# A three-stage transformer block in one launch: a step order of its own for each engine, found by a search, shorter steps, a program without a loop, and the next tile's K and Q projections among this tile's softmax

**Profiler page.** The page is one execution under the profiler, slowest core; times in us unless marked ns, Lnnn a source line. Parts: engine busy times, 40 slices in busy tenths (PEclk is TensorE's granted clock), DMA queues, the critical chain, the costliest instruction groups (busy, mean ns, idle before and its releaser), DMA issues.

```text
span 1128.7 us, 17837 instructions
## 1 busy us (share of the span) xinstructions
PE 1030.5 (91%) x5606; PEld 756.6 (67%) x5606; DVE 805.7 (71%) x1863; ACT 417.6 (37%) x1250; POOL 272.4 (24%) x293
## 2 busy tenths in 40 slices
PE   6667999899999999999999999999999999998998
PEld 5465667667676767767676776767667676766666
DVE  4486876849687695968769587786958777694632
ACT  1324342514335352532525244252524425252321
POOL 0103131222313122231312214131221313122221
PEclk9888999999999999999999999999999999999999
DMA  9330000000000000000000000000000000000000
GB/s 353 152 131 4 18 1 26 1 25 0 0 23 0 23 0 23 0 0 23 0 23 0 23 0 0 23 0 23 0 19 4 0 23 0 10 0 2 6 5 6
DMA packets 13254, 27.42 MB, mean 24 GB/s; under 512 B 3425, under 2 KB 9761, under 8 KB 12577
## 3 DMA queue, kind: packets, MB, share of 16 engines
q1 hardware_dynamic: 13216, 26.94, 6.8%
HBM read 24.84 MB, written 2.10 MB: 24 GB/s over the span
## 4 chain that ended last, share of the span: by engine, by line
PE 46%; DVE 32%; issue 13%; ACT 7%; DVEq 1%; POOL 1%; DMA 0%; ACTq 0%; SPq 0%; POOLq 0%
DVE q_rotary L1200 11%; PE ps_y L795 9%; DVE conv L1302 7%; PE ps_g L772 7%; PE ps_u L772 6%; PE ps L669 5%; ACT probs L893 3%; PE ps L660 3%; DVE gu L1373 3%; PE ps L743 2%; PE ps_t L785 2%; DVE probs L1216 2%; PE ps L611 2%; PE ps L728 2%; PE ps L635 1%
## 5 line engine op out<-in xcount | busy, mean ns | idle before, releaser
L1050 POOL TENSOR_TENSOR h<-gu,e_w 128x384 f32<-128x384 f32 x128 | 107.4, 839 | 494.3 <-DVE gu L1377 494.3
L772 PE MATMUL ps_g<-w_sb,xnT 128*128 128x384 f32 x480 | 183.2, 505 | 16.2 <-DVE gu L1377 15.2
L795 PE MATMUL ps_y<-w_sb,hT 128*128 128x256 f32 x768 | 188.7, 386 | 0.6 <-ACT hT L977 0.6
L772 PE MATMUL ps_u<-v_sb,xnT 128*128 128x384 f32 x480 | 174.4, 486 | 0.0
L795 PEld LDWEIGHTS ps_y<-w_sb,hT 128*128 128x128 f32 x768 | 141.9, 192 | 25.2 <-ACT hT L977 0.8
L970 ACT ACTIVATE g_th<-ps_g 128x384 f32<-128x384 f32 x120 | 58.2, 485 | 242.3 <-PE ps_u L772 242.3
L1200 DVE TENSOR_TENSOR q_rotary<-ps,c_sb 32x512 f32<-32x512 f32 (+1 forms) x192 | 133.0, 693 | 9.6 <-ACT qT L884 4.1
L772 PEld LDWEIGHTS ps_u<-v_sb,xnT 128*128 128x128 f32 x480 | 91.5, 191 | 64.1 <-issue 1.1
L772 PEld LDWEIGHTS ps_g<-w_sb,xnT 128*128 128x128 f32 x480 | 85.5, 195 | 69.9 <-DVE gu L1377 32.4
L1373 DVE SCALAR_TENSOR_TENSOR gu<-g_th,ps_g 128x384 f32<-128x384 f32 x120 | 66.0, 550 | 88.6 <-ACT g_th L970 88.2
L1302 DVE SCALAR_TENSOR_TENSOR conv<-xpad,p_sb,conv 128x128 f32<-128x128 f32 x240 | 120.4, 569 | 0.1
(11 more groups left out here) (158 smaller groups left out, 1472.4 us busy)
## 6 DMA issues: line engine op xcount, KB each, us to landing
w_sb<-w SPq DMA_DIRECT2D x2, 3072.0 KB, 18.6
ctx_sb<-ctxT SPq DMA_DIRECT2D x16, 256.0 KB, 2.7
v_sb<-v SPq DMA_DIRECT2D x1, 3072.0 KB, 19.0
x_in<-xt SPq DMA_DIRECT2D x16, 128.0 KB, 2.1
x_res<-xt SPq DMA_DIRECT2D x16, 128.0 KB, 2.0
w_sb<-w_o SPq DMA_DIRECT2D x1, 2048.0 KB, 9.4
out<-x SPq DMA_DIRECT2D x16, 128.0 KB, 1.7
win_sb<-w_in SPq DMA_DIRECT2D x1, 1160.0 KB, 11.8
```

Source lines behind the costliest of these rows:

```text
L772: ins = mm(bank[:, 0:GW], xnT[:, 2, c, :], w[:, c, g * GW:(g + 1) * GW], start=(c == 0), stop=(c == DC - 1))
L795: ins = mm(ps_y[:, 0:D], hT[:, g % 2, c, :], w2_sb[:, g * GC + c, :], start=(g == 0 and c == 0), stop=(g == G - 1 and c == GC - 1))
L1050: gp.tensor_tensor(h[:, g % 2, :].rearrange("p (e f) -> p e f", e=EG), gu[:, g % 2, :].rearrange("p (e f) -> p e f", e=EG), e_w[:, g * EG: ...
```

**Old kernel.**

- time, median of 3: 1134.48 us (1130.11 to 1134.72)
- profiled execution: its time, its span: 1130.91 us, 1128.7 us
- TensorE matmul busy: 1030.5 us, 91% of the span
- TensorE weight loads busy: 756.6 us, 67%
- VectorE busy: 805.7 us, 71%
- ScalarE busy: 417.6 us, 37%
- GpSimd busy: 272.4 us, 24%
- chain that ended last: PE 46%, DVE 32%, issue 13%, ACT 7%
- moved through DMA: 27.42 MB

**Task.**

```python
# x [32,64,256], ctx [32,1601,256], seg_id [32,64] in 0..127
def _L0_xattn_ref(q, kv, seg_id, ...):          # 16 heads, latent widths 64 (keys) and 96 (queries), rotary 64
    kv_c = kv @ W_kvc
    q_c = q @ W_dq
    q_nope, q_rope = q_c @ W_uq, _rope(q_c @ W_qr)
    k_nope, v, k_rope = kv_c @ W_uk, kv_c @ W_uv, _rope(kv_c @ W_kr)
    scores = (q_nope . k_nope + q_rope . k_rope) * scale
    good = (k_ids <= qs) & (k_ids >= qs - LOOKBACK)          # LOOKBACK = 8
    attn = softmax(where(good, scores, NEG))
    return (attn . v).reshape(b, lq, H * HD) @ W_o

def _L0_attn_ref(x, ...):                       # 8 heads of 64, state 64, 4 convolution taps
    z, xBC, dt = split(x @ W_in); dt = softplus(dt + dt_bias)
    xBC = silu(conv_b + sum(xp[:, k:k + T, :] * conv_w[:, k] for k in range(4)))
    h = h * dA_t + dt_t B_t x_t;  y_t = h . C_t   # a scan over the 64 tokens
    y = (y + D * xh) * silu(z)
    y = y * rsqrt(mean(y * y) + eps) * norm_w
    return y @ W_out

def _L0_ffn_ref(x, ...):                        # 32 experts of width 96, top 8 of softmax(x @ wg.T), renormalised
    h = silu(x @ w1[e]) * (x @ v1[e])
    return sum over the kept e of weight_e * (h @ w2[e])

x = x + _L0_xattn_ref(_layernorm(x), ctx_2048, seg_id, ...)
x = x + _L0_attn_ref(_layernorm(x), ...)
x = x + _L0_ffn_ref(_layernorm(x), ...)
```

**Change tried.** Each engine gets its own list of steps (ORDERS), each step with a lag: in turn n a step of lag d works on tile n-d. The steps are finer: the query projection is four steps for two, the gate and the up product of an expert group are separate, softmax, masking, transposes, the three layer norms and the 15 convolution taps are single steps. Attention is spread over two turns: the K and Q projections of the next tile (lag 0 on TensorE) lie in the turn that does the softmax of this one (lag 1); scan and experts follow at lags 2 and 3. For that k_sb and x1 hold two tiles. The loop is gone, and all turns are written out for each engine. The mask is computed on GpSimd instead of VectorE, the copy of the attention output moves from VectorE to ScalarE, the additions of epsilon from VectorE to GpSimd, and the last tiles' experts no longer take the attention's two banks as a second pair.

```diff
-ORDER = ["kv", "trm", "lg", "trb", "qc", "gu0", "kt", "qup0", "bc", "gu1", "tr0", "qup1", "xp", "gu2", "dn0",
-         "tr1", "z", "gu3", "tr2", "conv0", "sc0", "dn1", "tr3", "sc1", "rc0", "conv1", "conv2", "gu4", "rc1", "dn2",
-         "decay", "pt0", "conv3", "cth", "dn3", "gu5", "tr4", "pt1", "xh", "dn4", "gu6", "pv", "tr5", "scan", "ln1",
-         "gu7", "tr6", "scanT", "dn5", "so", "ln3", "tr7", "wide", "ao", "dn6", "ln2", "dn7", "moe_out"]
-
...
+ORDERS = {
+    "tensor": "xp:2 up1:3 tr0:3 ga2:3 z:2 up2:3 s0:1 ga3:3 tr1:3 dn0:3 s1:1 tr2:3 up3:3 dn1:3 kv:0 tra:0 ga4:3 "
+              "dn2:3 qc:0 up4:3 tr3:3 ga5:3 dec:2 kt:0 up5:3 tr4:3 ga6:3 pt00:1 dn3:3 pt01:1 xh:2 pt10:1 gr:2 up6:3 "
+              "dn4:3 pt11:1 tr5:3 pv0:1 ga7:3 scan:2 up7:3 pv1:1 tr6:3 yT:2 dn5:3 so:2 w_pe:1 tr7:3 q0:0 ao:1 trm:2 "
+              "dn6:3 q1:0 lg:2 dn7:3 ga0:2 q2:0 trb:1 up0:2 q3:0 ga1:2 bc:1",
+    "scalar": "a_q0:3 a_h7:6 a_xT2:5 a_q1:3 a_gt0:5 a_ge:5 a_q2:3 a_xT1:4 a_gt1:5 a_q3:3 a_pbc:4 a_h0:5 a_pxp:4 "
+              "a_dte:4 a_gt2:5 a_t0:4 a_t1:4 a_t2:4 a_t3:4 a_h1:5 a_e00:3 a_gt3:5 a_e01:3 a_xT0:2 a_h2:5 a_klat:2 "
+              "a_t4:4 a_gt4:5 a_e10:3 a_e11:3 a_qc:2 a_h3:5 a_gt5:5 a_zth:4 a_kT:2 a_cth:4 a_p00:3 a_dec:4 a_h4:5 "
+              "a_gt6:5 a_p01:3 a_xh:4 a_p10:3 a_p11:3 a_o0:3 a_h5:5 a_gt7:5 a_o1:3 a_yT:4 a_sq:4 a_h6:5 w_act:3",
+    "gpsimd": "p_din:4 p_w3:5 p_w4:5 p_mk:2 p_n0:3 p_n1:3 p_w5:5 p_xd:4 p_xs:4 p_w6:5 p_keep:5 p_w7:5 p_r3:4 p_r4:4 "
+              "p_r2:3 p_w0:4 p_r1:1 p_w1:4 p_w2:4",
+    "vector": "d_l2a:4 d_qa0:3 d_lgc:5 d_l2b:4 d_q1:3 d_lg0:5 d_qa1:3 d_gs0:5 d_q2:3 d_out:6 d_gp0:5 d_qa2:3 "
+              "d_lg1:5 d_gs1:5 d_dt0:4 d_q3:3 d_gp1:5 d_qa3:3 d_c10:4 d_gs2:5 d_c20:4 d_l1a:2 d_c30:4 d_c11:4 "
+              "d_c21:4 d_gp2:5 d_mk0:3 d_c12:4 d_mx0:3 d_dt1:4 d_mk1:3 d_gs3:5 d_l1b:2 d_dt2:4 d_mx1:3 d_gp3:5 "
+              "d_rot:2 d_c13:4 d_gs4:5 d_c22:4 d_c31:4 d_gp4:5 d_c14:4 d_c23:4 d_c32:4 d_rc0:3 d_c24:4 d_c33:4 "
+              "d_rc1:3 d_c34:4 d_gs5:5 d_gp5:5 d_zs:4 d_silu:4 d_gs6:5 d_gp6:5 d_gm:4 d_sw:4 d_y1:4 d_y2:4 d_gs7:5 "
+              "d_gp7:5 d_x2:4 d_l3a:4 w_dve:3 d_l3b:4 d_q0:2 d_x1:3",
+}
 
 
...
+        x1 = sb("x1", [P, 2, D])
         x2 = sb("x2", [P, D])
         x2_res = sb("x2_res", [P, D])
...
+        k_sb = sb("k_sb", [KEYS, 2, NB, KVC + R])
         k_cos = sb("k_cos", [KEYS, NB, R])
         k_sin = sb("k_sin", [KEYS, NB, R])
...
 
-        def turns(eng, run):
-
-
-            run(0, True, False, False)
-            run(1, True, True, False)
-            run(2, True, True, True)
-            with eng.Fori(3, T - 1) as n:
-                run(n, True, True, True)
-            run(T - 1, True, True, True)
-            run(T, False, True, True)
-            run(T + 1, False, False, True)
-
-        def run_order(steps, n, attn, scan, moe):
-            order = (FIRST_ORDER if not moe else ORDER if attn else CLOSING_ORDER if scan else LAST_ORDER)
-            for name in order:
-                chain, fn = steps.get(name, (None, None))
-                if fn is None:
-                    continue
-                if chain == "a" and attn:
-                    fn(n)
-                if chain == "s" and scan:
-                    fn(n - 1)
-                if chain == "m" and moe:
-                    fn(n - 2)
-                if chain == "next" and not (isinstance(n, int) and n + 1 >= T):
-                    fn(n + 1)
+        def run_order(engine, steps):
+
+            order = [(name, int(lag)) for name, lag in (step.split(":") for step in ORDERS[engine].split())]
+            for n in range(T + max(lag for _, lag in order)):
+                for name, lag in order:
+                    if 0 <= n - lag < T:
+                        steps[name](n - lag)
 
         def read_flag(eng):
...
-
-        def attention_over(t):
-
-            return isinstance(t, int) and t >= T - 2
-
-        def gate_up_banks(t, g):
-            return (ps[:, 0, :], ps[:, 1, :]) if attention_over(t) and g % 2 else (ps_g, ps_u)
-
 
         value_banks = (ps_g, ps_u, ps_t, ps_y)
         VB = len(value_banks)
...
-            with sp.Fori(2, T - 1) as n:
-                load(n + 1)
-                store(n - 2)
-            store(T - 3)
-            store(T - 2)
-            store(T - 1)
+            load(3)
+            for n in range(4, T):
+                store(n - 4)
+                load(n)
...
             def kv(t):
-                reuse(pe, x1_ready, t)
+                reuse(pe, masked, t * NB)
...
-            def q_up(pair):
-                def run(t):
-                    for n in (2 * pair, 2 * pair + 1):
-                        if n == 0:
-                            pe.wait_ge(qc_copied, t + 1)
-                        elif n == 1:
-                            pe.wait_ge(kt_copied, t + 1)
-                        else:
-                            pe.wait_ge(q_parts, t * 12 + 3 * (n - 1))
-                        for hh in range(HG):
-                            ins = mm(ps[:, 1 - n % 2, hh * P:(hh + 1) * P], wq_sb[:, HG * n + hh, :], qcT[:],
-                                     start=True, stop=True)
-                        ins.then_inc(qup_done, 1)
+            def q_up(n):
+                def run(t):
+                    if n == 0:
+                        reuse(pe, o_copied, t * NB)
+                        pe.wait_ge(qc_copied, t + 1)
+                    elif n == 1:
+                        reuse(pe, x1_ready, t)
+                        pe.wait_ge(kt_copied, t + 1)
+                    else:
+                        pe.wait_ge(q_parts, t * 12 + 3 * (n - 1))
+                    for hh in range(HG):
+                        ins = mm(ps[:, 1 - n % 2, hh * P:(hh + 1) * P], wq_sb[:, HG * n + hh, :], qcT[:],
+                                 start=True, stop=True)
+                    ins.then_inc(qup_done, 1)
...
-            def p_transpose(b):
-                def run(t):
+            def p_transpose(b, half):
+                def run(t):
+                    pe.wait_ge(prob_done, t * NB + b + 1)
                     if b == 0:
                         pe.wait_ge(masked, t * NB + 2)
+                        if t + 1 < T:
+                            pe.wait_ge(qc_copied if half else kt_copied, t + 2)
                     else:
-                        pe.wait_ge(pt_copied, t * 4 + 2)
-                    pe.wait_ge(prob_done, t * NB + b + 1)
-                    for half in range(2):
-                        for j in range(4):
-                            ins = nc.tensor.transpose(ps[:, half, j * P:(j + 1) * P], probs[:, b, 4 * half + j, :],
-                                                      ident)
-                        ins.then_inc(pt_done, 1)
-                return run
-
-            def pv(t):
-                pe.wait_ge(pt_copied, t * 4 + 4)
-                for b in range(NB):
+                        pe.wait_ge(pt_copied, t * 4 + half + 1)
+                    for j in range(4):
+                        ins = nc.tensor.transpose(ps[:, half, j * P:(j + 1) * P], probs[:, b, 4 * half + j, :], ident)
+                    ins.then_inc(pt_done, 1)
+                return run
+
+            def pv(b):
+                def run(t):
+                    pe.wait_ge(pt_copied, t * 4 + 3 + b)
                     for e in range(2):
-                        ins = mm(ps[e * KVC:(e + 1) * KVC, b, :], k_sb[:, b, 0:KVC], pT[:, b, e, :, :],
+                        ins = mm(ps[e * KVC:(e + 1) * KVC, b, :], k_sb[:, t % 2, b, 0:KVC], pT[:, b, e, :, :],
                                  start=True, stop=True)
                     ins.then_inc(pv_done, 1)
+                return run
...
-            def gate_up(g):
+            def gate(g):
                 def run(t):
                     if g == 0:
                         pe.wait_ge(lg_copied, t + 1)
-                    elif not attention_over(t):
-                        pe.wait_ge(gu_prod, t * G + g)
-                    elif g == 1:
-                        pe.wait_ge(x1_ready, T)
-                        pe.wait_ge(gu_prod, t * G)
                     else:
-                        pe.wait_ge(gu_prod, t * G + g - 1)
-                    for w, bank in zip((w1_sb, v1_sb), gate_up_banks(t, g)):
-                        for c in range(DC):
-                            ins = mm(bank[:, 0:GW], xnT[:, 2, c, :], w[:, c, g * GW:(g + 1) * GW],
-                                     start=(c == 0), stop=(c == DC - 1))
-                    ins.then_inc(gu_done, 1)
+                        pe.wait_ge(gsilu_done, t * G + g)
+                    for c in range(DC):
+                        ins = mm(ps_g[:, 0:GW], xnT[:, 2, c, :], w1_sb[:, c, g * GW:(g + 1) * GW],
+                                 start=(c == 0), stop=(c == DC - 1))
+                    ins.then_inc(gate_done, 1)
+                return run
+
+            def up(g):
+                def run(t):
+                    reuse(pe, gu_prod, t * G + g)
```

(188 more changed lines are left out.)

199 lines of the change are left out of this document (90 added, 109 removed).

**Predicted.** The prediction took TensorE to bound the kernel and summed 1134.5 - 37 (full turns) - 4 (first turns) + 17 (branch code) + 5 (extra lag) to about 1116 us, range 1088 to 1138.

**Effect.** The edit saved 5.0% of the run time.

The changed kernel takes 1076.63 us, median of 4 runs (1076.05 to 1077.02), against 1134.36 us before: a ratio of 0.9499, 95% interval 0.948 to 0.9519. It is faster by 57.7 us. Its profiled execution has a span of 1074.6 us against 1128.7 us.

What follows compares the result with a forecast made beforehand.

Steps and rivals of the forecast that it cites:

- TensorE bounds the kernel and an order can win only its idle time and its slow clock: Twelve full turns: TensorE busy 750.44 of 796.00 us; a new order can win 45.6 us idle and 6 us of clock.
- two thirds of this would come back, 37 of 52 us,: Full turns: removing waits such as the convolution's 1.53 us wins 37 us of 52 us of idle time and slow clock.
- the program written out would pay 17 us net at the branch over the long-context code: Branch ahead of the attention output: fresh code costs about 2 us a full turn, 22 us more, charged as 17 us.
- the first turns gain 4 us: First turns, with 26 us of TensorE idle time: the new order wins 4 us of it.
- one more turn of lag costs 5 us: Both ends of the pipeline: emptier turns and the loss of the second pair of expert banks cost 5 us.
- The rival, that GpSimd's added mask work slows VectorE,: With fetch stalls on VectorE and ScalarE, full turns stay 66 us, the extra turn costs 15: 1150 us; slower 0.15.

**Why the prediction was wrong in size.**

It forecast 1116 us (1088 to 1138), and the kernel took 1076.6 us. The direction was right; two terms were mis-sized and one had the wrong sign.

**The main cause.** The gain is the order in which each engine meets its steps, the lags and the placement of the next tile's projections included. With the new fine steps, the written-out program and the moved work, but in the coarse order of before, the kernel took 1149.3 us; with the new lists it took 1076.6 us. In a full turn TensorE's idle time fell from about 3.6 us to 0.5 us (65.60 us with 61.99 us of matmul work before, 61.82 us with 61.28 us after).

**That TensorE bounds the kernel and an order can win only its idle time and its slow clock** was right. Between the attention outputs of tiles 3 and 14 the kernel before spent 728.01 us with TensorE busy 688.41 us, the changed one 685.74 us with 674.91 us.

**That two thirds of this would come back, 37 of 52 us,** is the step that was mis-sized most. The 52 us were the twelve full turns' idle time, 45.6 us, and 6 us for the slow clock. Eleven of these turns, between the two outputs just named, became 42.3 us shorter in the changed kernel, what the branch costs there included; without the long-context branch they take 680.10 us, 47.9 us less than before, which for twelve turns is 52 us. That this equals the count is partly luck. TensorE's idle time in them fell from 39.6 us to 6.0 us, not to nothing, and its busy time by 14.3 us, more than the 6 us of clock. The kernel before ran slow behind the wait for the convolution in four of the twelve turns; in one of them two products took 2.11 and 2.64 us for 1.46 us each, so the four make some 7 us, an estimate. The rest is about 0.7 us in each turn at full clock (61.99 us of work before, 61.28 us after, and 61.73 us with the new steps in the coarse order), so it too goes with the order; what makes it was not looked into. The wait for the convolution went from 1.53 us to 0.35 us, and the half-speed products are gone from the full turns: the granted clock is 1.00 there, where it was 0.99. I had allowed for waits that a new order creates; this one creates none of over 0.4 us in a turn without a gap at the branch.

**That the program written out would pay 17 us net at the branch over the long-context code** had the right place and too large a size. Writing out the kernel before, alone, raised TensorE's waits behind the branch from 5.9 us in 4 places to 20.1 us in 10 and made the kernel slower by 0.84% (0.54% to 1.14%). The changed kernel has 11.7 us of such waits in 8 places, not in every turn, and leaving the branch out of it took all of them away and gained 14.7 us. But only four of them, 4.8 us, lie in the eleven full turns, where I had charged about 1.4 us for each turn, and there leaving the branch out gained 5.6 us; 9.3 us lie ahead of the fourth tile's attention output. I had taken the four gaps of the turns outside the loop for a price of every written-out turn. Why some turns escape was not tried, nor whether it is the fetching of code that TensorE waits for.

**That the first turns gain 4 us** came out at 2.1 us up to the fourth tile's attention output (241.26 to 239.20 us): the first tile's came 4.0 us later than before (61.46 against 57.45 us), and the three turns behind it made up 6.1 us. Without the branch the gain was 11.4 us (241.26 to 229.87 us).

**That one more turn of lag costs 5 us** had the wrong sign. What it costs is at most the 4.0 us at the start. From tile 14's attention output to tile 15's the new kernel needs 59.15 us, where it was 67.98 us: the projections of a seventeenth tile do not exist, which leaves 3.8 us less of matmul work (62.03 to 58.21 us), and TensorE's idle time fell from 5.95 to 0.94 us. The tail behind tile 15 is 90.5 us against 91.4 us. TensorE stays busy 85.4 of these 90.5 us even with one pair of expert banks.

**The rival, that GpSimd's added mask work slows VectorE,** did not come true as a cost. Single VectorE steps do last longer beside GpSimd's mask: in the changed kernel two convolution taps took 0.70 and 0.66 us there, where one with GpSimd idle took 0.35 us. But VectorE has room: with mask and attention copies back on it the kernel is slower by 6.6 us (1083.2 us), not faster.

**What the order does** is seen by undoing one piece of it. With only VectorE's 15 convolution taps put back in a block behind the softmax, the kernel took 1175.6 us, which is slower than before the change: the block holds VectorE for 9.0 us (two of its taps take 1.98 us each beside GpSimd's normalisation of the probabilities), a gate product cannot be taken out of its bank meanwhile, and TensorE idles 5.7 us and then runs one expert product at half speed (2.93 us for 1.46 us). In these lists, then, the single taps matter for the short expert steps that they let pass between them, which I had not named, and not for the convolution, which was in time in all turns but one. How much of the gain over the kernel before is theirs is not shown: there an expert step stood between the second and the third row of taps, and TensorE's long wait was for the convolution. What the placement of the K and Q projections is worth by itself stays open: moved alone in the coarse order the wait for the convolution was gone (from 24.1 to 2.5 us in all), but the first gate product waited 77.5 us in 15 turns for VectorE, and the kernel took 1273.5 us. That is one hand-made order, and it shows only that this placement in these coarse lists loses. Nor was it tried what the new lists win without the earlier release of the expert banks.

**What to carry to other kernels.**

Where one engine is busy for 95% of a turn, count its idle time and its half-speed time in one turn: that is about what a better order can win. Here TensorE's idle time in eleven turns fell from 39.6 to 10.8 us, and to 6.0 us without the branch. Break the long blocks of the helper engine into single steps that let short results through, since a bank that is read late costs the bound engine the wait and, as here behind 5.7 us, a spell of slow clock. Before writing out a loop for a new order, run the kernel before written out alone (here 0.84% slower), and look for waits for nothing visible behind every skipped branch; taking the branch out of the turns was worth 14.7 us here.

**What the runs showed of the hardware.**

In this case a skipped branch cost more in straight code than in a loop. The kernel before moved 0.47 MB of instructions with its loop and had 4 matmul waits for nothing visible at the branch; written out, it moved 1.50 MB and had 10, the longest 2.4 us. They come in spells: four turns in a row without one, then several with one of 0.7 to 2.4 us. The Trainium skill, page "Runtime: NRT & Kernel Launch", section "Instruction fetch mechanics", says that a taken branch whose target lies outside the code already fetched stalls until that code has been fetched. These runs agree in so far as the changed kernel has eight such waits behind the branch, 11.7 us, and without the branch none; that TensorE waits for code there, and why half of the passes escape, no run shows. The same section takes full unrolling as the better form; the measurement here says that unrolling alone, with the skipped branch left in, was 0.84% slower.

A convolution tap on VectorE that falls beside a GpSimd instruction can last as long as that instruction. In the kernel with the taps in a block, five taps took 2.98 us, but not 0.6 us each: four took 0.30 to 0.34 us, and the fourth in order 1.98 us, beside GpSimd's normalisation of the probabilities, which took 1.99 us (the taps' minimum, median and longest in ns, that tap, then GpSimd):

```profile
L1308 DVE SCALAR_TENSOR_TENSOR conv<-xpad,p_sb,conv x5: 295/342/1981, 499.7 to 502.4; 128x128 f32<-128x128 f32 x5
500.49 1.98 DVE L1308 SCALAR_TENSOR_TENSOR conv<-xpad,p_sb,conv 128x128 f32<-128x128 f32 x1
...
499.16 1.10 POOL L1026 TENSOR_SCALAR mask<-mask 128x256 f32<-128x256 f32 x1
500.33 1.99 POOL L1037 TENSOR_TENSOR probs<-probs,row_inv 128x1024 f32<-128x1024 f32 x1
502.92 1.90 POOL L1037 TENSOR_TENSOR probs<-probs,row_inv 128x1024 f32<-128x1024 f32 x1 [0.60 <-DVE row_inv L1251]
```

Over the changed kernel a tap's minimum, median and longest are 0.293, 0.346 and 1.991 us. The sum of the taps' busy time fell from 120.4 us to 99.3 us with the new order, although their number and size are unchanged, and was 136.5 us with the taps in a block.

After the wait of 5.74 us TensorE's granted clock was 0.50 for the next 2.9 us. After the wait of 1.53 us for the convolution, which the kernel before had in every full turn, products ran slow in four of the twelve turns and at full speed in the others.
